# A layer of gated linear attention and experts: six expert tiles pulled into the last routing, expert rows turned by TensorE, the causal mask moved to ScalarE and GpSimd

**Profile.** How to read it: one execution, slowest core, us unless ns; L and a number is a source line. 1 busy time by engine, 2 the same in 40 slices (tenths; PEclk the granted TensorE clock), 3 DMA queues, 4 the chain that set the end, 5 groups by cost and what they waited for, 6 DMA issues and landing times.

```text
span 652.6 us, 14709 instructions
## 1 busy us (share of the span) xinstructions
PE 542.7 (83%) x4299; PEld 443.5 (68%) x4300; DVE 430.1 (66%) x809; ACT 280.9 (43%) x582; POOL 395.8 (61%) x415
## 2 busy tenths in 40 slices
PE   0668889788979898841399999999999999999882
PEld 0246677667767776731288888888888888887661
DVE  3789899999999999457055555555555555555431
ACT  3426556365656473530143333334444433334340
POOL 1322345758576675666218777776777777787542
PEclk9878989879898898775599999999999999999997
DMA  8200614171625152424514544444444444443422
GB/s 241 87 2 0 194 61 159 41 222 60 213 77 188 56 180 74 163 97 138 141 19 65 61 57 64 65 65 63 65 60 64 61 61 64 65 60 47 61 29 23
DMA packets 80653, 57.32 MB, mean 88 GB/s; under 512 B 50914, under 2 KB 75106, under 8 KB 80610
## 3 DMA queue, kind: packets, MB, share of 16 engines
q1 hardware_dynamic: 67316, 38.97, 22.8%
q0 software_dynamic: 13296, 17.83, 16.6%
HBM read 22.79 MB, written 24.68 MB: 73 GB/s over the span
## 4 chain that ended last, share of the span: by engine, by line
PE 55%; DVE 28%; issue 6%; DMA 4%; ACT 3%; SPq 2%; POOL 1%; DVEq 0%; POOLq 0%; ACTq 0%
PE ps L550 29%; PE ps L564 14%; DVE ff L757 6%; PE ps L386 3%; DVE wes L835 3%; DVE st L712 2%; PE ps L560 2%; DVE onehot L808 2%; DVE ff L725 2%; DVE xr L844 2%; DVE qt L752 1%; DMA out<-x2T,xT 1%; DVE qq L746 1%; PE ps L379 1%; DMA qt<-wqkv 1%
## 5 line engine op out<-in xcount | busy, mean ns | idle before, releaser
L550 PE MATMUL ps<-rows,wes 128*128 128x256 f16 (+1 forms) x1872 | 203.3, 266 | 21.0 <-DMA rows<-dispatched_rows 19.7
L550 PEld LDWEIGHTS ps<-rows,wes 128*128 x1872 | 174.3, 98 | 45.6 <-issue 22.8
L1082 POOL DMA_INDIRECT out<-x2T,xT x71 | 114.9, 1618 | 91.5 <-DVE x2T L985 72.3
L1020 POOL DMA_INDIRECT dispatched_rows<-rows,dest x64 | 71.7, 1120 | 26.9 <-issue 24.4
L694 ACT ACTIVATE kk<-ps,b1s 128x256 f32<-128x256 f32 (+1 forms) x80 | 36.2, 453 | 95.5 <-PE ps L550 95.4
L694 ACT ACTIVATE qq<-ps,b1s 128x256 f32<-128x256 f32 (+1 forms) x76 | 34.8, 457 | 92.4 <-PE ps L550 92.3
L972 DVE TENSOR_SCALAR ff<-ff 128x1024 f32<-128x1024 f32 (+1 forms) x20 | 14.2, 710 | 89.1 <-ACT ff L696 89.1
L1071 POOL TENSOR_TENSOR wrow<-xT,pt 128x2 f32<-128x2 f32 (+1 forms) x39 | 56.4, 1447 | 9.7 <-DMA xT<-dispatched_rows 9.7
L972 DVE TENSOR_SCALAR at<-at 128x1024 f32<-128x1024 f32 (+1 forms) x19 | 13.2, 693 | 68.0 <-ACT at L696 68.0
L386 PE MATMUL ps<-xT,wp 128*128 128x512 f16 x192 | 48.2, 405 | 9.5 <-ACT kk L632 5.1
L564 PE MATMUL ps<-wes,ots 128*128 x432 | 53.4, 273 | 0.0
(11 more groups left out here) (146 smaller groups left out, 1013.7 us busy)
## 6 DMA issues: line engine op xcount, KB each, us to landing
wst<-we SPq DMA_DIRECT2D x24, 512.0 KB, 3.8
xs<-x SPq DMA_DIRECT2D x8, 512.0 KB, 4.7
xr<-x SPq DMA_DIRECT2D x8, 512.0 KB, 4.2
out<-xr SPq DMA_DIRECT2D x8, 512.0 KB, 2.9
dispatched_rows<-pads SPq DMA_DIRECT2D x9, 260.0 KB, 3.5
out<-x2T,xT POOLq DMA_INDIRECT x71, 3.9
dispatched_rows<-rows,dest POOLq DMA_INDIRECT x64, 3.5
qt<-wqkv SPq DMA_DIRECT2D x1, 768.0 KB, 7.7
```

The source lines that it names most:

```text
L550: mm = pe.matmul(bank(j)[:, g * RT:g * RT + i.rows], lhs, xTm(i)[:, 2 * c + k, :], start=n == 0, stop=n == len(terms) - 1)
L1020: pool.indirect_dma_start(rows_dram, bass.IndirectOffsetOnAxis(ap=dest[:, z.par, i, c_:c_ + 1], axis=0), rows_i[:, z.par, c_, :], None).th ...
L1082: pool.indirect_dma_start(out, bass.IndirectOffsetOnAxis(ap=meta(z, I32)[:, s, 0:1], axis=0), y_of(z)[:, s], None, compute_op=ALU.add).the ...
```

**Starting point.**

| | before |
|---|---|
| median of 3 runs | 654.83 us (653.61 to 657.65) |
| profiled execution | 654.47 us, span 652.6 us |
| 209 to 236 us (routing loop): busy of 27.00 us | DVE 26.25, PE 24.12, POOL 20.07, ACT 15.94 |
| 300 to 320 us (plan): busy of 20.00 us | DVE 8.34, POOL 8.11, PE 0.54 |
| 440 to 460 us (experts): busy of 20.00 us | PE 20.00, POOL 13.59, DVE 11.22, ACT 8.40 |
| granted TensorE clock, 209 to 236 / 300 to 320 / 440 to 460 us | 0.87 / 0.50 / 1.00 |

**Task.**

```python
h = ln(x)                                    # per token
q, f, v = silu(h @ Wq.T), sigmoid(h @ Wk.T), h @ Wv.T
k = 1 - f; g = log_sigmoid(f)                # 2 heads of 128
S = exp(g_t) * S + k_t v_t^T; o_t = q_t S    # scan over the 512 tokens of a sequence
x = x + rmsnorm(o, norm_w) @ Wo.T
h = ln(x)
weights, sel = top_k(h @ gate_w, 2); weights = softmax(weights)
y_e = swiglu(h @ dense_1[e].T + b1[e]) @ dense_2[e].T + b2[e]   # 8 experts, hidden 512
x = x + sum over the two chosen experts of weights * y_e
```

**Change tried.** Three things change together.

1. VectorE's masking of the scores goes. ScalarE copies the scores from PSUM to `at`, and GpSimd zeroes the part above the diagonal in place with one `affine_select` for each head, at the end of its order in each step. All eight dispatch DMAs now stand ahead of the first norm's arithmetic on GpSimd.
2. The dispatched rows are fp32 (the fp16 split on GpSimd goes). A tile is read by an ordinary DMA; TensorE turns it with 4 transposes for 256 rows, one tile ahead, and ScalarE and VectorE make the two fp16 halves. GpSimd takes six small steps for the weights of a tile's rows in place of four.
3. A plan of 17 VectorE steps, made from the counts of the first six sequences, names six tiles of 256 rows that are already full. They run in a "bridge" that interleaves them with the last two routings; the other 33 tiles are planned after it.

```diff
 # VectorE, one step
-                if p:
-                    masks(a)
 # ScalarE, one step, after kTs of head h
+                        act.wait_ge(S["a_done"], a.upto(NH, h + 1))
+                        wait(act, "ot_done", a.upto(NH, 0))
+                        act.activation(at[:, h], bank(4 + h).rearrange("p (c t) -> p c t", t=P), ACT.Copy).then_inc(S["sc_ready"], 1)
 # GpSimd
+            def causal(a, h):
+                wait_apart(pool, ("sc_ready", a.upto(NH, h + 1)))
+                pool.affine_select(at[:, h], at[:, h], [[0, C], [1, P]], ALU.is_ge, 0.0, base=0, channel_multiplier=-1)\
+                    .then_inc(S["at_ready"], 1)
...
                 if m:
                     rstd(b, mv2, "ln2_var", rs2, sh2, "rstd2", "ln2_mv", "xn2_ready")
                 if r:
-                    wait_apart(pool, ("route_b", z.upto(ROUTE_B)), ("rowlo_ready", z.upto(1)), ("tok_ready", z.upto(1)))
-                    dispatch(0)
-                    dispatch(1)
-                    dispatch(2)
+                    routed(z)
+                    for q in range(C):
+                        dispatch(z, q)
                 if t:
                     rstd(a2, mv1, "ln1_var", rs1, sh1, "rstd1", "ln1_mv", "xn_ready")
-                if r:
-                    dispatch(3)
+                if p:
+                    for h in range(NH):
+                        causal(a, h)
 # TensorE
             def states(b):
-                wait(pe, "at_ready", b.upto(2 * NH))
+                wait(pe, "at_ready", b.upto(NH))
...
+            def tile_transposed(i):
+                wait(pe, xg_in[i.slot], i.turn * 16 + 16)
...
+                for k in range(KD):
+                    for s in range(i.parts):
+                        mm = pe.transpose(tx_bank(i)[:, k * i.rows + s * P:k * i.rows + (s + 1) * P],
+                                          row_buffer(tile_rows, i)[:, s, k * P:(k + 1) * P], ident)
+                mm.then_inc(S["tx_done"], 1)
...
+            def bridge():
...
+                states(b)
+                transposed_x2(z)
+                outputs(b)
+                gates(z)
+                squares(b)
+                pe.wait_ge(S["early_done"], AHEAD)
+                tile_transposed(early[0])
+                mixed(b)
+                ranks(z)
+                tile_transposed(early[1])
+                up(early[0], expert(early[0]))
...
+                down(early[0], expert(early[0]))
+                gates(b, last=True)
...
+                ranks(b)
+                down(early[1], expert(early[1]))
+                for c in range(3, EARLY):
+                    if c + 1 < EARLY:
+                        tile_transposed(early[c + 1])
+                    up(early[c], expert(early[c]))
+                    down(early[c - 1], expert(early[c - 1]))
```

More of the change, by code:

```diff
@@ L218, in xTm, with row_buffer, tx_bank @@
         def xTm(i):
-            return flat(rows)[:, i.slot * 4 * RT:i.slot * 4 * RT + 4 * i.rows].rearrange("p (q t) -> p q t", t=i.rows)
-        def meta(i, dt):
-            return flat(xT).bitcast(dt)[:, i.slot * SR * 4:i.slot * SR * 4 + i.parts * 4].rearrange("p (s w) -> p s w", w=4)
+            return flat(xT)[:, i.par * 4 * RT:i.par * 4 * RT + 4 * i.rows].rearrange("p (q t) -> p q t", t=i.rows)
+        def row_buffer(t, i):
+            return t[:, i.slot // 2, i.slot % 2 * SR:i.slot % 2 * SR + i.parts]
+        def tx_bank(i):
+            return bank(4 if isinstance(i.n, int) and i.n <= EARLY else 4 + i.par)
         def silu_of(i):
@@ L274, in iterations @@
             pipelined(eng, 1, 4, one)
-            for c in range(5, NSEQ + 1):
+            for c in range(5, NSEQ - 1):
                 one(0, c)
@@ L308, in _, with tile_in, early_rows @@
             weights_in(1, 1)
+            def tile_in(j, c):
+                i = Tile(j, c)
+                wait_apart(sp, ("tx_done", i.upto(1, -3)),
+                               ("w_ready", i.upto(WSTEPS, -3 * WSTEPS)))
+                row = sp.value_load(roff[0:1, bass.ds(i.n, 1)], min_val=0, max_val=SPARE)
+                sp.dma_start(row_buffer(tile_words, i), rows_dram[bass.ds(row, i.rows), :].rearrange("(s p) n -> p s n", p=P)).then_inc(xg_in[i.slot], 16)
+            def early_rows(tiles):
+                sp.wait_ge(S["early_done"], AHEAD)
+                for i in range(2):
+                    sp.wait_ge(disp[i], 16 * 2 * C * (NSEQ - 2) // 2)
+                for c in tiles:
+                    sp.wait_ge(S["ot_done"], NH * (NSEQ - 1 if c < 2 else NSEQ))
+                    tile_in(0, c)
             def one(j, c):
@@ L337, in _ @@
                 one(0, c)
+            early_rows(range(4, EARLY))
             sp.wait_ge(S["plan_done"], 1)
@@ L346, in _ @@
                 sp.wait_ge(disp[i], 16 * 2 * C * NSEQ // 2)
[L348 to L357, removed]
+            tile_in(0, EARLY)
             pipelined(sp, 7, 30, tile_in, 4)
@@ L468, in mixed, with transposed_x2 @@
                         mm.then_inc(S["y_done"], 1)
-            def transposed_x2(b, last):
+            def transposed_x2(b, first=0, last=False):
                 wait(pe, "xn2_ready", b.upto(C))
-                if not last:
-                    wait(pe, "xT_ready", b.upto(2, 6))
+                if last:
+                    wait(pe, "x2_ready", b.upto(C))
+                else:
+                    wait(pe, "xT_ready", b.upto(2, 6 if b.n is not NSEQ - 2 else 4))
                 for k in range(KD):
                     for c in range(C):
-                        mm = pe.transpose(bank(k)[:, chunk(c)], xn2[:, c, k * P:(k + 1) * P], ident)
+                        mm = pe.transpose(bank(first + k)[:, chunk(c)], rows[:, b.par, c, k * P:(k + 1) * P], ident)
                     mm.then_inc(S["x2t_done"], 1)
@@ L538, in _ @@
             iterations(pe, one, 0)
+            def tile_transposed(i):
+                wait(pe, xg_in[i.slot], i.turn * 16 + 16)
+                single = isinstance(i.n, int) and i.n <= EARLY
+                wait(pe, "xl_ready", i.upto(1, 0 if single else -1))
+                for k in range(KD):
[3 more added lines that the diff above has]
+                mm.then_inc(S["tx_done"], 1)
             def up(i, e):
-                pe.wait_ge(xg_in[i.slot], i.turn * 16 + 16)
+                pe.wait_ge(S["xl_ready"], i.upto(1))
                 for j in range(FJ):
@@ L565, in down, with expert @@
                 mm.then_inc(S["g2_done"], 1)
-            def tile(j, c, u=True, d=True):
-                i = Tile(j, c)
-                if u:
[L570 to L577, removed]
+            def expert(i):
+                return pe.value_load(etab[0:1, bass.ds(i.n, 1)], min_val=0, max_val=E - 1)
@@ new lines, in tile @@
+            def tile(j, c, t=True, u=True):
+                i, z = Tile(j, c), Tile(j, c - 1)
+                if t:
+                    tile_transposed(Tile(j, c + 1))
+                if u:
+                    up(i, expert(i))
+                down(z, expert(z))
+            def bridge():
+                z, b = Seq(0, NSEQ - 2), Seq(0, NSEQ - 1)
+                early = [Tile(0, c) for c in range(EARLY + 1)]
+                states(b)
+                transposed_x2(z)
+                outputs(b)
+                gates(z)
+                squares(b)
+                pe.wait_ge(S["early_done"], AHEAD)
+                tile_transposed(early[0])
+                mixed(b)
+                ranks(z)
+                tile_transposed(early[1])
+                up(early[0], expert(early[0]))
+                tile_transposed(early[2])
+                up(early[1], expert(early[1]))
+                transposed_x2(b, first=6, last=True)
+                wait(pe, "x2T_ready", b.upto(KD))
+                pe.wait_ge(S["we_low"], NCH)
+                down(early[0], expert(early[0]))
+                gates(b, last=True)
+                tile_transposed(early[3])
+                up(early[2], expert(early[2]))
+                ranks(b)
[5 more added lines that the diff above has]
+                    down(early[c - 1], expert(early[c - 1]))
+                pe.wait_ge(S["plan_done"], PLAN)
+                tile_transposed(early[EARLY])
@@ L578, in _ @@
+            bridge()
+            tile(0, EARLY)
+            pipelined(pe, 7, 30, tile, 4)
+            for c in range(31, NT - 1):
                 tile(0, c)
[L579 to L582, removed]
+            tile(0, NT - 1, t=False)
+            tile(0, NT, t=False, u=False)
         @block.scalar
@@ L614, in high_half, with x2_columns, outputs_in, routing_words @@
                 act.activation(xT[:, 0], ps[:, 0:KD, :], ACT.Copy).then_inc(S["xT_ready"], 1)
+            def x2_columns(z, first=0):
+                for k in range(KD):
+                    act.wait_ge(S["x2t_done"], z.upto(KD, k + 1))
+                    wait(act, "lg_done", z.upto(1, 0))
+                    act.activation(x2T[:, k], bank(first + k), ACT.Copy).then_inc(S["x2T_ready"], 1)
+            def outputs_in(b):
```

(223 more changed lines are left out.)

294 lines of the change are left out of this document (141 added, 153 removed).

**Outcome.** The kernel now needs 8.0% more time.

The changed kernel takes 706.88 us (704.96 to 707.85, 4 runs) where the kernel before takes 654.22 us beside it: 1.080 times as long (95% interval 1.076 to 1.083), 52.7 us more. The profiled execution took 706.39 us, its span 704.3 us.

The account below looks back on a forecast made before the run. The prediction took a longer loop through GpSimd to bound the attention steps and TensorE the experts. Its terms, 655 + 75 (loop) - 28 (bridge) + 17 (transposes), gave about 719 us; it predicted 718, range 684 to 750.

Parts of the forecast that it names:

- a loop over GpSimd: Attention loop: masks behind everything else on GpSimd close a longer loop, about 44 us a step, 13 more than before.
- The loop's term: Six attention steps with dispatches and selections: some 70 us, plus 5 to 10 for TensorE's clock; 75 in the sum.
- The eight dispatches: GpSimd in a loop step: 10.6 us, from 25.9 to 36.5 us after VectorE's states.
- the first norm: GpSimd in a loop step, after the dispatches: another 3 to 4 us; the last two of six steps lack it.
- the two selections: GpSimd at the end of a loop step: about as much as two products of the same size, 2.5 us.
- TensorE's half clock: TensorE after the new idle time in the loop: may add 5 to 10 us in all.
- The gain between the attention and the experts: Bridge, 57 us before: first tile some 13 us in, routing and waits about 16, so 28 us gained.
- the interleaving: Bridge: routing interleaved on TensorE, with waits, takes about 16 us.
- The transposes: Expert stage, bound by TensorE: 142 transposes at 0.12 us add 17 us.
- GpSimd's longer order in this stage: Expert stage: GpSimd's extra steps bring it close to the tile's period too; no size given.
- The other side that the forecast named: GpSimd reaches selections in time, step falls to VectorE's 28.5 us, about 628 us; faster by over 1% had chance 0.08.

**Why the prediction was right, and where its terms were off.**

The main cause, stated outright: GpSimd works through its instructions in program order, and the selections that finish the causal mask stood behind eight dispatch DMAs and the first norm's arithmetic. The next step's chunk states on TensorE, and with them the first work of VectorE, waited for them. Copied scores lay ready at 232.72 us and were selected from 246.83, behind 13.0 us of other work; a loop step grew from 31.1 us to 42.1. With nothing but the selections moved ahead of the dispatches the kernel took 626.9 us instead of 706.9, and with nothing but the selections placed last the kernel before went from 655.7 us (its median beside these runs; 654.2 beside the changed kernel) to 728.1.

- Forecast: 718 us (its own sum gives 719), from a loop over GpSimd that makes a step about 44 us long. Measured: 706.9 us, steps of 42.1 us, and 39.4 us for those without a first norm (forecast: 10 us lost in each, some 41). The mechanism was right, link by link: from VectorE's statistics over the second norm, the dispatches, the first norm, the selections and TensorE's states back to VectorE.
- The loop's term, 75 us, measured 63.4: the last attention states start at 326.69 us instead of 263.28. The six steps that have both dispatches and selections cost 59.9 us where 70 were forecast, and one step before them, without dispatches, 3.4. One of the six cost only 6.1, by chance, since that step of the kernel before took 35.4 us. The eight dispatches were sized well (10.6 us forecast, 10.5 from 233.83 to 244.34). Too large were the first norm, 3 to 4 us, which took 2.4 with VectorE idle beside it, and the two selections, 2.5 us, sized by two-input products of the same size; they took 1.23. The Trainium skill, "GPSIMD Engine Reference", section 4.1 (Engine selection), has GpSimd about half as fast as VectorE at two-input operations and near line rate at one-input ones; the trace agrees as far as it goes, with 0.64 us for a one-input selection and 1.25 for a two-input product of 128x512, for which VectorE took 0.69.
- TensorE's half clock was in part counted twice: the states' 2.93 us, at a granted clock of 0.50 after 12.6 us of idle time, were already the upper bound in the forecast step (1.5 to 2.9), and 5 to 10 us were added for it again. In the stretch after them, 251 to 258 us, the clock was 0.95. Outside its one wait of 13.9 us VectorE went through the step in 28.2 us, so a slower TensorE cost it next to nothing there.
- The gain between the attention and the experts was forecast as 28 us net and came out as 27.3, by luck: two errors cancelled. The first expert tile was to start 13 us after the last states; it started after 23.8. Some 4 of the 10.8 us are a wait ahead of the read of its rows: the plan of the early tiles was ready at 334.7 us, but in the sync engine's order the read stands behind a weight chunk, which waited for ScalarE's and VectorE's halves until 338.8. After that come the read, 3.5 us, and 4.6 us of output projection between the first transposes and the first expert matmul; which of these the 13 left out, the forecast does not say. In return the interleaving cost about 6 us, not 16, if all is put down to it that the expert stage lost beyond its transposes: 21.6 - 15.6. So 33.3 - 6 = 27.3 us came back. The 6 is a remainder and not a measured cost; with the selections or the masks placed otherwise the same remainder was 7 to 9 us.
- The transposes were forecast at 17 us for 142 of them, 0.12 us each (eight in 1.04 us are 0.13). A tile of 256 rows takes 8.93 us instead of 8.49, its four transposes 0.44 us: 142 x 0.11 = 15.6 us. GpSimd's longer order in this stage was not binding: TensorE was busy for 60.00 of 60 us, GpSimd for 45.97. The Trainium skill, "TensorE: Matmul & The Clock Gate", Part 4 (PE-mode transpose), has about 275 ns for a transpose within a kernel. The trace agrees for one by itself, with a median of 273 ns over the 142; but back to back they overlap, four in 0.60 us, and each adds only 0.11 us to the tile.
- The other side that the forecast named, selections that come in time, steps of 28.5 us and 628 us in all, is what the kernel does when they stand ahead of the dispatches: 28.7 us and 626.9. With VectorE's masks put back instead it took 632.5 us. So the rest of the change is worth over 20 us, and moving the masks off VectorE 5.6 more (the times of the four runs on either side do not overlap); the place of two GpSimd instructions turned that into a loss.

**What to carry to other kernels.**

Before work is moved to a less busy engine, write down what waits for its result and what stands ahead of it in that engine's order: here 1.2 us of work on an engine that was busy for 20 of 27 us cost 11 us a step, since it was queued behind 13 us that it did not need. Put what closes a loop between engines first, and what nothing waits for within the step (here the dispatches) last. When an engine has slack, price the new chain once around, not the busy share.

**What the runs showed of the hardware.**

In these traces VectorE and GpSimd hold each other up, beside the semaphores at which they meet, and mean times hide it. In five steps of the kernel before two small VectorE products of the routing (128x32) took 1.38 to 1.51 us, and ended with the GpSimd product that ran beside them; with VectorE's masks put back in the changed kernel GpSimd was done before they began, and they took 0.29 or 0.30. With the selections ahead of the dispatches they ran beside a product again in four steps, and took 1.39 to 1.52. The largest case: one weight chunk took VectorE 6.14 us, where the median of its 24 is 1.22. It lasted while GpSimd worked through a split, a copy and two products, the last of which ended at 128.72 us, and it ended 1.1 us behind that. Its 4.9 us over the median are more than that step, of 35.4 us, took over its neighbours of some 31.3:

```profile
123.67 6.14 DVE L835 SCALAR_TENSOR_TENSOR wes<-wst,wes 128x1024 f32 x1
...
124.04 2.12 POOL L1034 TENSOR_TENSOR rows<-xn,rows 128x1024 f16<-128x1024 f32 x1
...
126.10 0.19 POOL L1036 COPY rows<-cfs 128x4 int32 x1
...
126.25 2.47 POOL L1026 TENSOR_TENSOR kk<-kk,ff 128x512 f32<-128x512 f32 x2
```

The other way, with the selections ahead of the dispatches, a dispatch that took 0.96 us just before took 2.73 beside VectorE's scan:

```profile
191.75 0.96 POOL L1187 DMA_INDIRECT dispatched_rows<-rows,dest  x1 [0.30 <-issue]
...
192.70 2.28 DVE L840 TENSOR_TENSOR_SCAN ff<-dd,resets 128x1024 f32<-128x1024 f32 x1
...
193.02 2.73 POOL L1187 DMA_INDIRECT dispatched_rows<-rows,dest  x1 [0.30 <-issue]
```

The Trainium skill, "GPSIMD Engine Reference", section 8 (Key points), says that GpSimd shares its SBUF interfaces with VectorE, and that they contend when VectorE's instruction has two SBUF inputs or runs in a 2-port mode. These rows agree with it, since the small products, the chunk and the scan have two SBUF inputs each, and only the rows say by how much here. That the overlap is the cause is read from where the long instructions end; no run took the two engines apart for it. What decides which of the two waits was not tried.
